# Biases of values and output projection folded into one gated constant row of the residual input

## The edit

A constant row `ga * (bv @ Wo.T + bo)` is computed during setup (four float32 products, one spread of bv over columns, one add and one multiply on VectorE), stored as a fifth modulation row, and loaded with the others. GpSimd adds it to the rows of x, once for each tile of 128 tokens, at the head of a unit of its loop; VectorE's residual waits for that. The products of three bias rows leave the value projection and the output projection. The two biases are no longer split into bfloat16 parts.

```diff
-        mod_rows = sb("mod_rows", [P, 2, 3, D])
+        mod_rows = sb("mod_rows", [P, 2, 4, D])
+        bv_t = sb("bv_t", [P, KC])
+        bv_all = sb("bv_all", [P, KC, B])
...
-            for n, b_ in enumerate((bq, bk, bv, bo)):
-                sp.dma_start(bias_f[n * BR // 4:(n + 1) * BR // 4, :], b_.rearrange("(a n) -> a n", n=64)).then_inc(bias_loaded, 16)
+            for n, b_ in enumerate((bq, bk)):
+                sp.dma_start(bias_f[n * BR // 2:(n + 1) * BR // 2, :], b_.rearrange("(a n) -> a n", n=64)).then_inc(bias_loaded, 16)
...
+            sp.dma_start(bv_t[:, :], bv.rearrange("(c p) -> p c", p=P), allow_slow_non_contiguous=True).then_inc(const_loaded, 16)
+            sp.dma_start(bo_rows, bo.partition_broadcast(B)).then_inc(const_loaded, 16)
...
-                sp.dma_start(mod_rows[:, b % 2, :, :], mods_dram[1:4, b, :].partition_broadcast(P)).then_inc(mods_loaded[b % 2], 16)
+                sp.dma_start(mod_rows[:, b % 2, :, :], mods_dram[1:5, b, :].partition_broadcast(P)).then_inc(mods_loaded[b % 2], 16)
...
+            def add_const(X):
+
+                par, t = place(X)
+                if t == 0:
+                    pool.wait_ge(xr_loaded[par], 16 * (X // (2 * QT) + 1))
+                    pool.wait_ge(mods_loaded[par], 16 * (X // (2 * QT) + 1))
+                x_row = rows[:, par, t, D:2 * D]
+                nc.gpsimd.tensor_tensor(x_row, x_row, mod_rows[:, par, 3, :], ALU.add).then_inc(const_added, 1)
...
                 T = U + LEAD
+                if U >= QT - 1:
+                    add_const(U - QT + 1)
+                if U == NU - 1:
+                    for X in range(NT - QT + 1, NT):
+                        add_const(X)
                 clear_future(U, 0)
                 if T < NT:
                     rotate(T)
...
+            def constant_row(ps):
+
+                pe.wait_ge(wt_kept, 4)
+                pe.wait_ge(bv_spread, 1)
+                for k in range(KC):
+                    last = mm(ps[0:B, 0:D], bv_all[:, k, :], w_o[:, k, :], start=(k == 0), stop=(k == KC - 1))
+                last.then_inc(const_ps, 1)
...
             def project_v(T, ps, kept_before):
 
                 ge(pe, kt_kept, kept_before)
-                mm(ps[:, 0:D], ones3[:, :], bias3[:, 2 * D:3 * D], start=True, stop=False)
                 for k in range(KC):
-                    last = mm(ps[:, 0:D], h_t[:, k, :], w_qkv[:, k, 2 * D:3 * D], start=False, stop=(k == KC - 1))
+                    last = mm(ps[:, 0:D], h_t[:, k, :], w_qkv[:, k, 2 * D:3 * D], start=(k == 0), stop=(k == KC - 1))
                 last.then_inc(v_ps, 1)
...
             def project_out(X, ps):
                 pe.wait_ge(att_kept, X + 1)
                 o = ps[:, KC * P:KC * P + D]
-                mm(o, ones3[:, :], bias3[:, 3 * D:4 * D], start=True, stop=False, skip_group_check=True)
                 for k in range(KC):
-                    last = mm(o, att_t[:, X % 2, k, :], w_o[:, k, :], start=False, stop=(k == KC - 1), skip_group_check=True)
+                    last = mm(o, att_t[:, X % 2, k, :], w_o[:, k, :], start=(k == 0), stop=(k == KC - 1), skip_group_check=True)
                 last.then_inc(o_ps, 1)
 
...
                 if T == 2:
+                    constant_row(ps_max[:, 1, :])
                     raw_gates(ps_nd)
...
-                nc.vector.scalar_tensor_tensor(out=g, in0=mod_s, scalar=-1.0, in1=mod_m, op0=ALU.add,
-                                               op1=ALU.mult).then_inc(gates_done, 1)
+                link(nc.vector.scalar_tensor_tensor(out=g, in0=mod_s, scalar=-1.0, in1=mod_m, op0=ALU.add, op1=ALU.mult))
+                dve.wait_ge(const_ps, 1)
+                link(nc.vector.tensor_tensor(mod_r[:, 4, :], ps_max[0:B, 1, 0:D], bo_rows, ALU.add))
+                nc.vector.tensor_tensor(mod_r[:, 4, :], mod_r[:, 4, :], mod_r[:, 1, :], ALU.mult).then_inc(gates_done, 1)
...
+                dve.wait_ge(const_added, X + 1)
                 dve.wait_ge(o_ps, X + 1)
                 nc.vector.tensor_tensor(gated[:, :], ps[:, KC * P:KC * P + D], mod_rows[:, par, 0, :], ALU.mult).then_inc(gated_done, 1)
...
+                    dve.wait_ge(const_loaded, 32)
+                    nc.vector.tensor_copy(bv_all[:, :, :], bv_t[:, :, None].to_broadcast([P, KC, B])).then_inc(bv_spread, 1)
                     keep_mods()
```

More of the change, by code:

```diff
@@ L75, in build @@
         row_dram = nc.dram_tensor("row_dram", [B * S, ROW], F32, kind="Internal").ap()
-        mods_dram = nc.dram_tensor("mods_dram", [4, B, D], F32, kind="Internal").ap()
+        mods_dram = nc.dram_tensor("mods_dram", [5, B, D], F32, kind="Internal").ap()
         def sb(name, shape, dt=F32):
@@ L165, in attention_part @@
         sin_t = sb("sin_t", [P, QT, DK])
-        bias3 = sb("bias3", [3, 4 * D], BF16)
+        bias3 = sb("bias3", [3, 2 * D], BF16)
         ones3 = sb("ones3", [3, P], BF16)
@@ L183, in attention_part @@
         c_t = prob[:, 1, 1280:1280 + KC * B].rearrange("p (c b) -> p c b", c=KC)
[L184 to L187, removed]
+        mod_r = prob[0:B, 1, 1536:1536 + 5 * D].rearrange("p (g d) -> p g d", g=5)
+        mod_s = prob[0:B, 1, 2816:2816 + 2 * D].rearrange("p (g d) -> p g d", g=2)
+        mod_m = prob[0:B, 1, 3328:3328 + 2 * D].rearrange("p (g d) -> p g d", g=2)
+        bo_rows = prob[0:B, 1, 3840:3840 + D]
+        BR = 2 * D // 64
         bias_f = sb("bias_f", [BR, 64])
@@ L218, in attention_part @@
         xr_loaded = [sem("xr_loaded0"), sem("xr_loaded1")]
+        const_loaded, bv_spread, const_ps, const_added = sem("const_loaded"), sem("bv_spread"), sem("const_ps"), sem("const_added")
         mods_loaded = [sem("mods_loaded0"), sem("mods_loaded1")]
@@ L914, in _ @@
             nc.vector.tensor_tensor(c_silu, c_sb, one_plus, ALU.mult).then_inc(silu_done, 1)
-            dve.wait_ge(bias_loaded, 64)
+            dve.wait_ge(bias_loaded, 32)
             for n in range(3):
```

## What the kernel has to compute

```python
x = L0_attn_x                                  # [8, 512, 256]
mod = (_silu(c) @ wmod).reshape(8, 6, 1, 256)
sa, ca, ga, sb, cb, gb = (mod[:, n] for n in range(6))
ga = (2 * (ga >= 0) - 1) * jnp.maximum(jnp.abs(ga), 0.25)
gb = (2 * (gb >= 0) - 1) * jnp.maximum(jnp.abs(gb), 0.25)
h = _layernorm(x) * (1 + ca) + sa
Q, K, V = h @ Wq.T + bq, h @ Wk.T + bk, h @ Wv.T + bv      # 16 heads of 16
weights = softmax(where(causal, rope(Q) @ rope(K).T / 4, -1e6))
x = x + ga * ((weights @ V) @ Wo.T + bo)
h = _layernorm(x) * (1 + cb) + sb
x = x + gb * switch_ffn(h)                     # 8 experts, one for each token
```

## Baseline

| | |
|---|---|
| median of the timed runs | 899.52 us |
| the profiled execution | 909.5 us, span 907.8 us, mean granted clock 0.919 |
| PE busy | 743.5 us (82%) |
| DVE busy | 614.7 us (68%) |
| ACT busy | 493.0 us (54%) |
| POOL busy | 425.7 us (47%) |

### Profiler output for the unedited kernel

One profiled execution on the slowest core, in us unless ns is written; L12 is line 12 of the kernel. 1 busy time (PEld: TensorE's weight loads), 2 busy tenths in 40 slices (PEclk: granted clock), 3 DMA queues, 4 the chain that ended last, 5 costly groups with the idle time before them and its releaser, 6 DMA issues. The chain is left out here.

```text
span 907.8 us, 20475 instructions
## 1 busy us (share of the span) xinstructions
PE 743.5 (82%) x7220; PEld 432.3 (48%) x7220; DVE 614.7 (68%) x1260; ACT 493.0 (54%) x984; POOL 425.7 (47%) x539
## 2 busy tenths in 40 slices
PE   4944899999999999999998787210899899899894
PEld 3421434545444445454443334100676676677673
DVE  4753788888888888888886653450376666666674
ACT  1322877878787878787877672100343343344331
POOL 3311444767676667676756567401034333333331
PEclk9977899999999999999998886555799999999998
DMA  6056223323426235252262451596032212122200
GB/s 212 3 121 145 84 81 94 93 72 112 140 71 180 72 112 140 70 142 86 70 158 71 125 126 69 215 426 218 2 94 83 81 61 79 60 76 72 63 23 1
DMA packets 60175, 95.39 MB, mean 105 GB/s; under 512 B 10548, under 2 KB 43437, under 8 KB 59056
## 3 DMA queue, kind: packets, MB, share of 16 engines
q1 hardware_dynamic: 50880, 77.25, 27.7%
q0 software_dynamic: 4992, 16.81, 6.1%
q10 hardware_dynamic: 4208, 0.03, 0.3%
HBM read 67.39 MB, written 34.52 MB: 112 GB/s over the span
## 5 line engine op out<-in xcount | busy, mean ns | idle before, releaser
L1005 DVE TENSOR_REDUCE row_max<-ps_max 128x2 f32<-128x1024 f32 (+2 forms) x192 | 199.9, 1041 | 34.3 <-PE ps_max L577 32.8
L832 ACT ACTIVATE prob<-ps_sc 128x1024 f32<-128x1024 f32 (+1 forms) x192 | 169.3, 882 | 73.7 <-PE ps_sc L604 71.3
L392 POOL TENSOR_SCALAR_AFFINE_SELECT prob<-prob 128x512 f32<-128x512 f32 x128 | 83.6, 653 | 162.2 <-ACT prob L832 162.2
L1421 PE MATMUL ps_h<-tok_t,w_all 128*128 128x128 f16 x1872 | 157.2, 221 | 3.0 <-issue 1.8
L1421 PEld LDWEIGHTS ps_h<-tok_t,w_all 128*128 x1872 | 132.7, 99 | 44.5 <-issue 5.7
L104 POOL DMA_INDIRECT slots<-row_dram,token x39 | 46.6, 1194 | 199.0 <-DVE y L1522 155.1
L1477 ACT ACTIVATE hid<-ps_h,b_t 128x128 f32<-128x128 f32 x312 | 89.0, 372 | 60.6 <-PE ps_h L1421 60.5
L1437 PE MATMUL ps_y<-w_all,hid_hi 128*128 x312 | 119.2, 383 | 1.1 <-DVE hid_lo L1508 1.1
L617 PE MATMUL ps_pv<-prob,v_sb 128*32 128x512 f32 (+3 forms) x1024 | 100.0, 464 | 0.1
L1468 ACT ACTIVATE tok_t<-ps_x 128x256 f16<-128x256 f32 x39 | 15.0, 384 | 147.6 <-PE ps_x L1406 147.6
L570 PE MATMUL ps_max<-k_t,q_t 64*128 64x256 f16 (+3 forms) x512 | 70.3, 312 | 25.5 <-DVE row_max L1005 21.1
(11 more groups left out here) (254 smaller groups left out, 1391.8 us busy)
## 6 DMA issues: line engine op xcount, KB each, us to landing
raw<-w SPq DMA_DIRECT2D x64, 256.0 KB, 3.1
w_dram<-halves SPq DMA_DIRECT2D x64, 256.0 KB, 3.4
w_all<-w_dram SPq DMA_DIRECT2D x8, 2048.0 KB, 23.7
row_dram<-rows SPq DMA_DIRECT2D x8, 1024.0 KB, 7.0
xs<-x SPq DMA_DIRECT2D x8, 512.0 KB, 4.5
rows<-x SPq DMA_DIRECT2D x8, 512.0 KB, 6.5
row_dram<-mods_dram SPq DMA_DIRECT2D x1, 4096.0 KB
mod_rows<-mods_dram SPq DMA_DIRECT2D x8, 384.0 KB, 11.8
```

The source lines that it names most:

```text
L392: nc.gpsimd.affine_select(out=diag, in_=diag, compare_op=ALU.is_ge, fill=0.0, base=0, pattern=[[0, HG], [1, P]], channel_multiplier=-1).th ...
L832: nc.scalar.activation(p_kb[:, :, first * L:(first + n) * L], ps_sc[:, :, 0:n * L], ACT.Exp, scale=SCALE).then_inc(exp_done, 1)
L1005: nc.vector.tensor_reduce(dst, ps_max[:, :, 0:n * L].rearrange("p j (m l) -> p j m l", m=n), AX.X, ALU.max).then_inc(max_done, 1)
L1421: last = mm(o, w[:, :, k, f, :][:, bass.ds(e, 1), :].rearrange("p e m -> p (e m)"), tok_t[:, j % 2, part, k, :], start=(n == 0 and f % HF ...
```

## Expected

The prediction took attention's 32 units of about 14.8 us as shared tightly by TensorE and VectorE. It summed 899.5 - 7 + 3 + 3 = 898.5, with a little from the value bias 897.5 us, range 889 to 906.

## Timing with the edit

Run time went up by 0.83%.

The changed kernel takes 909.39 us (median of 16 runs, 904.84 to 914.48) against 902.04 us of the kernel before beside it: a ratio of 1.0083, with a 95% interval of 1.0060 to 1.0106. It is 0.8% slower, some 7 us, where 897.5 us had been forecast from a median before of 899.5 us. A ratio is worked out from fast executions alone, and it can differ from the quotient of the two medians by up to 0.2%. The two profiled executions do not show the difference directly: that of the kernel before took 909.5 us, 7.5 us over its own median, and that of the changed kernel 908.6 us. The clock granted to TensorE does not explain it: in both first traces it was 0.99 between 95 and 510 us and 0.99 between 640 and 890 us.

A forecast was written before the change was run, and what follows sets the result against it.

The forecast's parts named there:

- What the removed products are worth: Attention units and four later projections: output bias products gone save 0.21 us each, 7 us; value bias adds little.
- What setup and wider loads cost: Setup before the gates are stored: extra products, VectorE operations and a spread, plus perhaps 1 us for larger loads; 3 us.
- What the collision costs: GpSimd's addition beside VectorE's residual in attention units: VectorE waits some 0.4 us in one unit of four; 3 us.
- The strongest way to the slower side: Attention units: GpSimd goes ahead of VectorE's residual in every one, 28 x 0.55 = 15 us on VectorE's chain, hence 912 us.

## Looking back

### Why the prediction was wrong

It gave 897.5 us with a range of 889 to 906; the changed kernel took 909.39 us, beyond the range and on the other side of the kernel before. Some 2.5 us of the miss are its base, a median before of 899.5 us of three runs that became 902.04 us with sixteen; the rest is the change itself, forecast at -2 us and measured at +7. The mechanisms it named are there in the traces, but two of its costs were sized too small. The main causes of the measured outcome are these two, together larger than the gain: loads of modulation rows that grew from 384 to 512 KB, and a GpSimd addition that collides with VectorE. Put on one after the other, by ratios to the kernel before: with the two bias products left out and nothing else the kernel takes 0.9953 of the time; with the constant row computed and stored as well 0.9952; with the wider loads 1.0017; with the addition 1.0083. In a run of about 902 us that is -4.2, -0.1, +5.9 and +6.0 us, with 95% intervals of about 2.4, 4.4, 4.2 and 2.9 us to either side, so which of the two costs is the larger is not settled. Up to the start of the expert stage, the traces give 4.1 us for the wider loads and 4.9 us for the addition. By the medians taken beside each other, the addition is 909.39 - 905.14 = 4.3 us, and it adds 4.4 us to the loop of attention.

- **What the removed products are worth: 7 us.** The size was right in attention: 7.4 us between the first and the thirtieth unit (426.6 to 419.2 us). Units of 14.7 to 14.8 us fell to 14.5, and those of 15.46 to 15.04: 0.2 to 0.4 us each, between the issue spacing of one product and of two. Which of the two products gave how much was not tried apart. With the products left out alone the timed median fell by 3.7 us (interval 1.8 to 6.7), though the expert stage started 11 us earlier in the trace. That stage then took 271.4 us, against 272.0 and 264.5 us in two traces of the kernel before. Where the rest of the gain went is not shown.

- **What setup and wider loads cost: 3 us, 1 of them for the loads.** This is the first step that failed, and it is a term that was mis-sized. The loads alone are 0.65% or 5.9 us: changed kernel without its addition, with wide and with narrow loads, 1.0017 against 0.9952 (each against the kernel before on its own chip; interval 0.2 to 1.1%). The reverse trial agrees: four rows instead of three in the kernel before, one of them read by nothing, made it 0.71% slower (0.26 to 1.16). The prediction had looked for their price in setup alone. But six of the eight loads are issued inside the loop, on the queue that also stores the weight pieces, and there they delay stores that ScalarE waits for. ScalarE's wait for a store late in attention grew from at most 0.54 us (three traces with the attention of the kernel before) to 2.86 us, and the last step between two negations of maxima from about 13 to 15.4 us. With narrow loads that step went back to 12.98 us, and the wait was 0.93 us. Computing the row was priced at 2 us, and the traces give 1 to 2: the stretch from the first bias product of setup to the store of the modulation rows took 23.80 us with the value bias products left out, and 25.82 (narrow loads) and 24.80 us (wide) with the row computed as well. What was put at nothing there is the gain of setup: its own value bias products went too. So that stretch took 24.67 us before and 24.74 after.

- **What the collision costs: 3 us, from one unit in four.** The mechanism was right, and this is the second term mis-sized, by its count of units. VectorE was expected to come first in three units of four. In the kernel before, its addition did start ahead of the end of GpSimd's weight piece in three of four, but in two of these three by only 0.05 to 0.07 us, and the one unit that had been read had the largest lead, 0.15 us. In the changed kernel, of 22 units between 170 and 490 us, VectorE's residual addition took 1.00 to 1.01 us in five (both start together), 0.65 to 0.89 us in six (GpSimd starts 0.12 to 0.36 us ahead), and 0.42 to 0.54 us in the other eleven. So half of the units collide, and the mean over 14 of them rose from 427 to 690 ns. Not all of it lengthens a unit: of eight successive units three were as short as without any addition, and five were 0.23 to 0.59 us longer. The sum in the loop was 4.4 us. The strongest way to the slower side, in which GpSimd wins in every unit and costs 15 us, did not come about; its 912 us counted the collision twice, as 15 us in place of the 3 give 909.5. A cost of that size did come about another way, when the addition was moved to a place where VectorE reads only PSUM: what stood behind it in GpSimd's order was pushed onto other VectorE operations (the subtractions for the low halves went from 443 and 419 to 739 and 747 ns), most units rose to 15.23 us and the time to 914.06 us.

The Trainium skill states in "GPSIMD Engine Reference", sections Specifications and Key points, that GpSimd shares its SBUF interfaces with VectorE, with contention for VectorE instructions that have two SBUF inputs or run in a 2-port mode. The trace agrees: the residual addition, two SBUF inputs, took 1.01 us beside GpSimd's, while the gating product ahead of it, with one input in PSUM, took 0.41 to 0.42 us in all 32 units, beside GpSimd's weight piece in the steady ones.

What stays open: the traces account for about 3.5 of the 7 us between the medians of the two kernels, expert stage left aside. In the mean of three traces with the attention of the kernel before and two with that of the changed one, the end of the first stall came 0.8 us later, the loop was 1.6 shorter, the last step 2.7 longer and the way from there to the experts 1.5 longer; the expert stage varies by 7.5 us from one execution to the next without any edit. Whether that stage lasts longer on average in the changed kernel was not settled. It would fit that the kernel with only the bias products left out gained less in its median than in its attention, too. Shifting the places of its instructions with tiny products moved neither kernel by more than its interval, but both towards each other, by 2.3 and 1.7 us, so part of the gap may lie there.

### What to carry to other kernels

A product taken off the busiest engine is worth about its issue spacing, 0.21 us here, in the stage that it leaves, and its replacement has to be priced in every place it touches: an addition on an idle engine by what it and its neighbours in that engine's order will now overlap, in every kind of unit and not in one, and a wider load by what stands behind it on its queue each time it recurs, not only the first time. A gap of 1.2 us on GpSimd is not free when VectorE, whose chain paces the unit, has an operation with two SBUF inputs in it, and a lead of 0.06 us between two engines is none. And before two traces are compared by their ends, a second trace of the same kernel shows which stages repeat: one did to 0.1 us, another varied by 7.5.

### What the runs showed of the hardware that was not expected

- Who starts first decides who pays, and the loser ends a fixed time behind the winner. Started together, VectorE's addition took 1.01 us instead of 0.43 and GpSimd's its usual 0.72; with GpSimd 0.20 us ahead, VectorE's took 0.81, and with GpSimd 0.35 us ahead 0.66; each time it ended 0.28 to 0.29 us after GpSimd's. With VectorE 0.10 us ahead, VectorE's took 0.43 and GpSimd's 0.91, and with VectorE 0.21 us ahead GpSimd's took 0.90; both ended 0.58 us after VectorE's.
- A load of 384 KB spread over 128 partitions landed 12.1 us after issue, and one of 512 KB 14.2 us; 512 KB of plain rows took 6.1 us behind the first and 8.2 us behind the second. Over the ten traces these medians were 11.8 to 12.2 and 13.7 to 14.2 us, and 6.1 to 6.8 and 8.2 to 8.5 us.
- The expert stage, with instructions and data unaltered, took 264.5 to 272.0 us. The difference goes with the time TensorE waits for gathers: 7.0 us in the shortest of these traces, 14.8 us in one of 271.4 us.
